# Experts in steps of 512, 256 and 128 slots, the down products two chunks behind the gates

## What was changed

- The block of 256 slots gives way to 128-slot units. There are 45 steps in nine groups; the steps of a group take 1, 4, 2, 4 and 4 units (128, 512, 256, 512, 512 slots), 135 units in all (17280 slots, where 71 steps of 256 were 18176).
- The plan on the chip deals each expert's units to the 27 steps of four, then what is left to the 9 steps of two and the 8 later steps of one. The very first step of one is always the first unit of expert 0. The plan has about three times as many small VectorE operations.
- Gate and up products take the step's 128, 256 or 512 slots as moving columns. Down products keep 256 moving columns and one set for each 128 slots. They are now issued chunk by chunk, two 128-row chunks of the hidden width behind the gates, and the last two chunks fall into the next step.
- Weights lie in memory, and are split, in four pieces of 1536 columns, each with the W1, W3 and W2 rows of two chunks. They are still split once in each step and fetched only where the buffer holds another expert.
- Token transposes write to one bank for each half of the width; the split tokens are held twice.

The plan's first and last operations, the semaphore arithmetic and the ScalarE side, which mirrors VectorE's, are cut from the diff below.

```diff
@@ -22,17 +22,22 @@
 CAP = -(-T * TOPK * 5 // (4 * NE))
 C = D // P
 FC = F // P
-BLK = 256
-JT = BLK // P
-EBLK = CAP // BLK
-STEPS = T * TOPK // BLK + NE - 1
-UNROLL = 4
-PAIRS = FC // 2
-PIECES = 6
-PIECE = 3 * C * F // PIECES
+BLK = 4 * P
+SIZES = (1, 4, 2, 4, 4)
+GROUPS = 9
+STEPS = GROUPS * len(SIZES)
+LOOP = 2 * len(SIZES)
+BIGS, MIDS, SMALLS = 3 * GROUPS, GROUPS, GROUPS - 1
+UNITS = CAP // P
+TABS = 5
+PIECES = 4
+COLS = F // PIECES
+PIECE = 6 * COLS
 TABLE_ROWS = NE * CAP + BLK
-assert EBLK * BLK == CAP and S == D == C * P and PIECE == F == FC * P
-CONSTANTS = 13
+BEHIND = 2
+assert UNITS * P == CAP and S == D == COLS == C * P and FC == 2 * PIECES
+assert BIGS * 4 + MIDS * 2 + SMALLS + 1 == T * TOPK // P + NE - 1
+CONSTANTS = 14
 TWO_ONES = float(np.array(0x3F803F80, np.uint32).view(np.float32))
 CLAMP = 10000.0
...
-        xeT_hi = sb("xeT_hi", [P, C, BLK], F32R)
-        xeT_lo = sb("xeT_lo", [P, C, BLK], F32R)
-        sg = [sb(f"sg{p}", [P, 2, BLK]) for p in (0, 1)]
-        hid = [sb(f"hid{p}", [P, 2, BLK]) for p in (0, 1)]
-        hid_hi = sb("hid_hi", [P, FC, BLK], F32R)
-        hid_lo = sb("hid_lo", [P, FC, BLK], F32R)
-        ye = [sb(f"ye{p}", [P, JT, D]) for p in (0, 1)]
+        w_raw = [w_raw0, sb("w_raw1", [P, PIECES, PIECE])]
+        w_hi = [w_hi0, sb("w_hi1", [P, PIECES, PIECE], F32R)]
+        w_lo = [w_lo0, sb("w_lo1", [P, PIECES, PIECE], F32R)]
+        xeT_hi = [sb(f"xeT_hi{p}", [P, C, BLK], F32R) for p in (0, 1)]
+        xeT_lo = [sb(f"xeT_lo{p}", [P, C, BLK], F32R) for p in (0, 1)]
+        sg = [sb(f"sg{p}", [P, BLK]) for p in (0, 1)]
+        hid = [sb(f"hid{p}", [P, BLK]) for p in (0, 1)]
+        hid_hi = [sb(f"hid_hi{p}", [P, BLK], F32R) for p in range(4)]
...
+        def act_steps(s):
+
+            return total(s, lambda k: int(size(k) > 1))
+
+        def chunk(s, f):
+
+            return s * FC + f
+
+        def own_split(j):
+
+            return {0: 2, 3: 3} if size(j - 1) < 4 else {}
+
+        def next_split(j):
+
+            return {1: {5: 0, 7: 1}, 2: {5: 0, 6: 1}, 4: {4: 0, 5: 1, 6: 2, 7: 3}}[size(j)]
+
+        def out_at(j, t):
+
+            return (t, 0) if size(j) == 2 else (t // 2, t % 2)
+
+        def take_at(s, j):
+
+            if s.i is None and s.first == 0:
+                return FC - 1
+            return 3 if size(j) < 4 else 5
+
+        def turn_at(s, j):
+
+            return take_at(s, j) if s.i is None and s.first == 0 else take_at(s, j) - 1
 
...
                 def step(s, j):
-                    more = exists(s, 1)
-                    early = 0 if s.i is None and s.first == 0 else PAIRS
-                    for f in range(PAIRS):
-                        if more and f < early:
-                            split_high(s + 1, j + 1, f)
-                        gate(s, f)
+                    for f in range(FC):
+                        if exists(s, -1) and f == BEHIND and size(j - 1) > 1:
+                            weigh_out(s - 1, j - 1)
+                        gate(s, j, f)
                         if f >= 1:
-                            hidden_high(s, f - 1)
-                    hidden_high(s, PAIRS - 1)
-                    if more:
-                        take_high(s + 1, j + 1)
-                        for n in range(early, PIECES):
-                            split_high(s + 1, j + 1, n)
-                    weigh_out(s, j)
+                            hidden_high(s, j, f - 1)
+                        elif exists(s, -1):
+                            hidden_high(s - 1, j - 1, FC - 1)
...
+                def deal(n, quota, width):
+
+                    tally(dve.tensor_tensor(jobs_to[:, :, :], upto[:, :, :],
+                                            jobs[:, n, :].unsqueeze(1).to_broadcast([P, NE, NE]), ALU.mult))
+                    tally(dve.tensor_tensor(spans[:, n, :], begin_at[:, n, 1:NE + 1], begin_at[:, n, 0:NE], ALU.subtract))
+                    after()
+                    tally(dve.tensor_reduce(last_job[:, n, :], jobs_to[:, :, :], AX.X, ALU.add))
+                    tally(dve.scalar_tensor_tensor(out=jumps[:, n, :], in0=jobs[:, n, :], scalar=-float(width),
+                                                   in1=spans[:, n, :], op0=ALU.mult, op1=ALU.add))
+                    after()
+                    tally(dve.tensor_tensor(past[:, 0:quota, :],
+                                            last_job[:, n, :].unsqueeze(1).to_broadcast([P, quota, NE]),
+                                            step_no[:, 0:quota].unsqueeze(2).to_broadcast([P, quota, NE]), ALU.is_le))
+                    after()
+                    tally(dve.tensor_tensor(past_jumps[:, 0:quota, :], past[:, 0:quota, :],
+                                            jumps[:, n, :].unsqueeze(1).to_broadcast([P, quota, NE]), ALU.mult))
+                    tally(dve.tensor_reduce(expert_f[:, n, 0:quota], past[:, 0:quota, :], AX.X, ALU.add))
+                    after()
+                    tally(dve.tensor_reduce(unit_f[:, n, 0:quota], past_jumps[:, 0:quota, :], AX.X, ALU.add))
+                    tally(dve.tensor_scalar(expert_f[:, n, 0:quota], expert_f[:, n, 0:quota], float(NE - 1), float(P),
...
+                def pass_on(n, quota, width, more):
+
+                    tally(dve.tensor_tensor(room[:, n, :], last_job[:, n, :], jobs[:, n, :], ALU.subtract))
+                    after()
+                    tally(dve.tensor_scalar(room[:, n, :], room[:, n, :], -1.0, float(quota), ALU.mult, ALU.add))
+                    after()
+                    tally(dve.scalar_tensor_tensor(out=used[:, n, :], in0=room[:, n, :], scalar=0.0, in1=jobs[:, n, :],
+                                                   op0=ALU.max, op1=ALU.min))
+                    after()
+                    tally(dve.scalar_tensor_tensor(out=begin_at[:, n + 1, 0:NE], in0=used[:, n, :], scalar=float(width),
+                                                   in1=begin_at[:, n, 0:NE], op0=ALU.mult, op1=ALU.add))
+                    tally(dve.tensor_tensor(room[:, n, :], jobs[:, n, :], used[:, n, :], ALU.subtract))
+                    after()
+                    tally(dve.scalar_tensor_tensor(out=jobs[:, n + 1, :], in0=room[:, n, :], scalar=2.0,
+                                                   in1=more[:, :], op0=ALU.mult, op1=ALU.add))
+                    after()
+
+                deal(0, BIGS, 4)
+                for src, dst in ((expert_f, expert_at), (unit_f, group_f)):
...
-                dve.wait_ge(plan_step, 13)
-                dve.scalar_tensor_tensor(out=group_f[:, :], in0=expert_f[:, :], scalar=float(EBLK), in1=block_f[:, :],
-                                         op0=ALU.mult, op1=ALU.add).then_inc(plan_step, 1)
-                dve.wait_ge(plan_step, 14)
-                dve.tensor_scalar(group_f[:, :], group_f[:, :], float(NE * EBLK), float(P), ALU.min, ALU.mult)\
-                    .then_inc(plan_step, 1)
-                dve.wait_ge(plan_step, 15)
-                dve.tensor_scalar(group_row[:, :], group_f[:, :], lane[:, 0:1], None, ALU.add)\
+                dve.tensor_scalar(group_row[:, 1:2], group_f[:, 0, 1:2], lane[:, 0:1], None, ALU.add)\
...
+                tally(dve.tensor_copy(group_f[:, :, 2], unit_f[:, 1, 0:MIDS]))
+                pass_on(1, MIDS, 2, ones_of)
+                deal(2, SMALLS, 1)
+                tally(dve.tensor_copy(expert_at[:, 1:GROUPS, 0], expert_f[:, 2, 0:SMALLS]))
+                tally(dve.tensor_copy(group_f[:, 1:GROUPS, 0], unit_f[:, 2, 0:SMALLS]))
+                after()
...
                 def step(s, j):
-                    more = exists(s, 1)
-                    early = 0 if s.i is None and s.first == 0 else PAIRS
-                    for f in range(PAIRS):
-                        if more and f < early:
-                            split_low(s + 1, j + 1, f)
-                        hidden(s, f)
+                    for f in range(FC):
+                        if exists(s, -1) and f == BEHIND:
+                            weigh_out(s - 1, j - 1)
+                        hidden(s, j, f)
                         if f >= 1:
-                            hidden_low(s, f - 1)
-                    hidden_low(s, PAIRS - 1)
-                    if more:
-                        take_low(s + 1, j + 1)
-                        for n in range(early, PIECES):
-                            split_low(s + 1, j + 1, n)
-                    weigh_out(s, j)
+                            hidden_low(s, j, f - 1)
+                        elif exists(s, -1):
+                            hidden_low(s - 1, j - 1, FC - 1)
+                        if exists(s, -1) and f in own_split(j):
...
             def turn(s, j):
 
                 b = j % 2
-                if not (s.i is None and s.first < 2):
-                    pe.wait_ge(xeT_lo_ready, (s - 1).value)
-                pe.wait_ge(xe_in[b], (half_of(s, b) * (JT * 16) + JT * 16).value)
-                for c in range(C):
-                    for t in range(JT):
```

(169 more changed lines are left out.)

246 lines of the change are left out of this document (149 added, 97 removed).

## The program it belongs to

```python
xe = jnp.zeros((E, cap + 1, D), x.dtype).at[experts, pos_safe].set(xf[tokens])[:, :cap]
h = jax.nn.silu(jnp.einsum('ecd,edf->ecf', xe, W1)) * jnp.einsum('ecd,edf->ecf', xe, W3)
ye = jnp.einsum('ecf,efd->ecd', h, W2)
yp = ye[experts, jnp.minimum(pos_safe, cap - 1)]
out = jnp.zeros((T, D), x.dtype).at[tokens].add(wk[:, None] * yp)   # T = 8192, E = 8, D = 256, f: 1024
```

## The kernel as it stood

| | before |
| --- | --- |
| median of 3 runs | 2171.53 us (2165.82 to 2173.53) |
| profiled execution | 2163.85 us, span 2162.1 us |
| granted TensorE clock, mean | 0.986 |
| PE busy | 2055.8 us (95%) |
| PEld (weight load) busy | 1844.0 us (85%) |
| DVE busy | 1628.9 us (75%) |
| ACT busy | 1286.3 us (59%) |
| POOL busy | 947.0 us (44%) |
| DMA | 192.10 MB, mean 89 GB/s |
| chain that ended last | PE 86%, DVE 5%, ACT 3%, issue 3% |

### Its profile

How to read it: one execution, slowest core, us unless ns; L and a number is a source line. 1 busy time by engine, 2 the same in 40 slices (tenths; PEclk the granted TensorE clock), 3 DMA queues, 4 the chain that set the end, 5 groups by cost and what they waited for, 6 DMA issues and landing times.

```text
span 2162.1 us, 50611 instructions
## 1 busy us (share of the span) xinstructions
PE 2055.8 (95%) x17460; PEld 1844.0 (85%) x17460; DVE 1628.9 (75%) x3322; ACT 1286.3 (59%) x2170; POOL 947.0 (44%) x914
## 2 busy tenths in 40 slices
PE   5899999999999998599999999999999999999998
PEld 4577777777777776499999999999999999999998
DVE  6788888888888886487777777777777777777775
ACT  2465656556665566366666666666666666666664
POOL 3233333433334341364455555554555444555552
PEclk8899999999999999799999999999999999999999
DMA  3466566655655653221412422314214133132210
GB/s 112 127 135 125 130 130 132 127 135 133 131 124 134 131 123 117 74 36 26 141 29 35 139 32 51 118 31 138 38 27 144 29 85 85 29 89 77 31 20 3
DMA packets 150558, 192.10 MB, mean 89 GB/s; under 512 B 35528, under 2 KB 131406, under 8 KB 148464
## 3 DMA queue, kind: packets, MB, share of 16 engines
q1 hardware_dynamic: 106752, 110.23, 22.4%
q0 software_dynamic: 43760, 81.27, 15.3%
HBM read 306.40 MB, written 60.85 MB: 170 GB/s over the span
## 4 chain that ended last, share of the span: by engine, by line
PE 86%; DVE 5%; ACT 3%; issue 3%; DMA 1%; SPq 1%; POOL 0%; DVEq 0%; ACTq 0%; POOLq 0%
PE bank L1407 21%; PE bank L1409 21%; PE bank L1408 21%; PE bank L1475 6%; PE bank L1414 6%; PE bank L1463 3%; PE bank L1446 3%; DVE mx L1017 2%; PE bank L1402 2%; PE bank L1593 1%; PE bank L1512 1%; DMA kst<-parts_rows 1%; ACT probs L778 1%; DVE xT_lo L1001 1%; PE bank L1485 1%
## 5 line engine op out<-in xcount | busy, mean ns | idle before, releaser
L1407 PE MATMUL bank<-xeT_hi,w_lo 128*128 128x256 f32 x2272 | 641.9, 283 | 2.4 <-DVE xeT_lo L1269 1.5
L1409 PE MATMUL bank<-xeT_hi,w_hi 128*128 128x256 f32 x2272 | 641.6, 282 | 0.0
L1408 PE MATMUL bank<-xeT_lo,w_hi 128*128 128x256 f32 x2272 | 641.1, 282 | 0.0
L1263 DVE TENSOR_TENSOR w_lo<-w_raw,w_hi 128x1024 fp32r<-128x1024 f32 x426 | 513.7, 1221 | 150.0 <-ACT w_hi L832 140.3
L832 ACT ACTIVATE w_hi<-w_raw 128x1024 fp32r<-128x1024 f32 x426 | 439.5, 1050 | 0.0
L1407 PEld LDWEIGHTS bank<-xeT_hi,w_lo 128*128 128x128 f32 x2272 | 432.2, 190 | 3.0 <-issue 1.9
L1408 PEld LDWEIGHTS bank<-xeT_lo,w_hi 128*128 128x128 f32 x2272 | 432.1, 190 | 0.0
L1409 PEld LDWEIGHTS bank<-xeT_hi,w_hi 128*128 128x128 f32 x2272 | 432.1, 190 | 0.0
L778 ACT ACTIVATE probs<-bank 128x512 f32<-128x512 f32 x512 | 297.4, 605 | 218.2 <-PE bank L1463 217.9
L1017 DVE TENSOR_REDUCE mx<-bank 128x2 f32<-128x512 f32 x512 | 342.9, 688 | 63.7 <-PE bank L1446 48.4
L1407 PE MATMUL bank<-w_hi,hid_lo 128*128 128x256 f32 x1136 | 326.4, 287 | 0.0
(11 more groups left out here) (174 smaller groups left out, 3476.3 us busy)
## 6 DMA issues: line engine op xcount, KB each, us to landing
kst<-parts_rows SPq DMA_DIRECT2D x384, 64.0 KB, 2.6
parts_rows<-qparts SPq DMA_DIRECT2D x32, 384.0 KB, 3.2
parts_rows<-kparts SPq DMA_DIRECT2D x32, 384.0 KB, 2.7
qst<-parts_rows SPq DMA_DIRECT2D x64, 192.0 KB, 3.0
x_tok<-in_x SPq DMA_DIRECT2D x32, 256.0 KB, 5.2
out_x<-x_tok SPq DMA_DIRECT2D x32, 256.0 KB
qst<-parts_rows SPq DMA_DIRECT2D x64, 128.0 KB, 3.1
y_rows<-y_tok SPq DMA_DIRECT2D x32, 256.0 KB, 2.2
```

The source lines that it names most:

```text
L1263: dve.tensor_tensor(piece(w_lo[b], n), piece(w_raw[b], n), piece(w_hi[b], n), ALU.subtract)\
L1407: pe.matmul(dst, st_lo, mv_hi, start=start, stop=False)
L1408: pe.matmul(dst, st_hi, mv_lo, start=False, stop=False)
L1409: return pe.matmul(dst, st_hi, mv_hi, start=False, stop=stop)
```

## Measured

The kernel needs nearly the same time, 0.46% less.

The changed kernel took 2160.47 us (median of 6 runs, 2157.68 to 2161.32) against 2170.22 us before (6 runs, 2165.82 to 2173.53): a ratio of 0.9954, 95% interval 0.994 to 0.9968. It is faster by some 10 us, half a percent, where 59 us were forecast. On another chip it took 2165.47 us against 2171.78 (ratio 0.9965, 0.9952 to 0.9979).

A forecast was written before the change was run, and what follows sets the result against it. TensorE was taken to bound the expert part: new steps of 886, 158 and 127 us sum to 1171, 71 us under the old 1242; with some 12 us given back, 2112 us was predicted, range 2088 to 2146.

The forecast's parts named there:

- TensorE bounds the expert part: Expert part, 1300 to 1700 us: TensorE busy for all 400 us, DVE for 301 and ACT for 254.
- 256 columns cost 0.119 us because of the weight load, so that 512 cost 0.214: Gate and up matmuls at full clock: weight load sets 0.119 us at 256 columns; 512 take 0.214, 128 about 0.115.
- One-unit steps cost 14.1 us each: Expert steps of 128 slots: 96 x 0.115 + 24 x 0.119 + 0.2 = 14.1 us, times 9 is 127.
- the sum: All expert steps: 886 us for 27 of four units, 158 for 9 of two, 127 for 9 of one; 1171.
- The first step at full clock: Start of the expert part: the first one-unit step counted like the other eight, at 14.1 us.
- Down products at 0.119 us: Down matmuls in every expert step, 256 moving columns: 0.119 us each, as before the change.
- Some 12 us given back by stalls, plan and end: Loss set against the saving: short stalls in one-unit steps, a longer plan, four scatters of about 1.5 us for two.
- The base of 1242 us (71 old steps of 17.5 us): Expert part before the change: 71 steps of some 17.5 us, 1242 us, from which the saving of 71 us was taken.
- The way that the prediction named to a slower kernel: Expert part: 512 columns at twice 0.119 us (62 us more), step waits about 3 us (135 more), near 2310; slower 0.05.

## Afterwards

### Why the prediction was wrong

The main cause of the measured outcome is TensorE's price of an fp32r matmul at each width, in a part of the kernel that TensorE bounds throughout. The change cut the columns by 4.9%, worth 61 us at the old price. But 7% of the slots (9 of 135 units) went into one-unit steps of 128 slots, whose 864 gate matmuls of 128 columns cost 0.121 us each on average (0.110 at full clock), as much as 256 columns (0.119), and this gave back 53 us. The 512-column matmuls, at 0.231 us, were only 3% cheaper for a column than those of 256, worth 20 us. Down products took 8.5 us more than at the old price and the end of the kernel 7.5. What is left is 10.9 us (18.4 us in the expert part, less 7.5). In the two traces 7.1 of them were lost to a later start of the expert part; the medians show 10 us.

- **TensorE bounds the expert part: right.** It is busy for 398.7 of 400 us in the middle, and DVE and ACT fell to 243 and 209 us without a gain.
- **256 columns cost 0.119 us because of the weight load, so that 512 cost 0.214: wrong, and the step that failed.** In a run with rows of 96 matmuls and no other engine at work, 128 and 64 columns show that a floor exists, but at 0.111 us. Above it the price goes by columns, 0.457 ns each. I had taken two readings for one. The 0.21 us of 256 columns at half clock was taken for the price of the columns and carried over to full clock, but there 64 and 128 columns cost 0.213 us as well, and at full clock an fp32r column costs some 10% more than the clock says. And 0.11 us between loads was near enough to 0.119 to be mistaken for it. With nothing else at work 512 columns took 0.234 us, so no contention is in it. In the kernel the term was 600.1 us where 2592 x 0.214 is 554.7: 45 us, by far the largest part of the miss.
- **One-unit steps cost 14.1 us each: right for the gates of eight of nine.** Their gates took 10.6 us each (84.6 over 8), for 11.0 in the sum. Widened to 256 columns they took only 7.1 us more in all.
- **The first step at full clock: missed.** The sum had 14.1 us for it. From its first transpose to the transposes of the next step it took 25.7 (906.4 to 932.1), with nine of its 24 down products still to come. Its 96 gate matmuls were 0.21 us apart at the granted clock of 0.50 (1.2 GHz), although TensorE was never idle between them. With 100 extra matmuls ahead that raised the clock, it fell again 3 us into the step. With 256 columns in this step alone the clock rose 6 us after its first transpose and the gates took 15.6 us for 20.0. Why the clock stays low or falls with 128 columns is open.
- **Down products at 0.119 us: short.** They took 401.3 us for 385.6: the low clock at the start, two returns of TensorE to the head of its loop at 1.3 us each, and a slightly higher distance than I read (0.121 before as well).
- **Some 12 us given back by stalls, plan and end: too little, and in the wrong place.** The end alone took 7.5 us more: two more scatters 1.85 us apart, and 3.3 us more behind the last one, since the last step now moves tokens (0.52 MB) where that of before moved none. Another 21 us above the sum lie in the down products and the one-unit gates. The plan's length held up nothing that the traces of the two kernels show: TensorE's one long wait at the start was for tokens, 16.1 us, and 17.6 before.
- **The base of 1242 us (71 old steps of 17.5 us) was low.** The 71 steps took 1255.4 us with their start, which made the forecast 13 us too pessimistic and hid part of the miss.
- **The way that the prediction named to a slower kernel: half of it came.** It had 512 columns at twice 0.119 us, 62 us more, and waits on weights or tokens in every step. The first came in the main: 0.231 us, and 45 of the 62 us. The second did not: after the first tokens TensorE waited for no DMA, with 30 MB more moved.

The forecast had 48 us too few: 45 from the price of 512 columns, 21 from other terms of the steps (16 in downs, 5 in the one-unit gates), 7.5 at the end, less the 12 set aside and the 13 of the low base.

### What to carry to other kernels

Read a matmul's price as a curve before choosing widths: two widths at full clock, and a floor from rows with few columns; the value at half clock did not tell the one at full clock here. With fp32r here, 256 columns are just above the floor, so 512 gain 3% and 128 save 8% for half the columns. Cutting padding with narrow steps pays where the bounding engine's price falls with the columns, and below 256 columns here it hardly did.

When a time and a trace disagree on which theory holds, add up the disputed instructions in the trace: the run with the wide matmuls cut in two was 35 us slower than the changed kernel, and only 19 of them were those matmuls.

### What the runs showed of the hardware

- fp32r matmuls at full clock, with no other engine at work: 0.234, 0.177, 0.118, 0.112 and 0.111 us apart for 512, 384, 256, 128 and 64 columns; bf16 0.216, 0.109 and 0.056 us for 512, 256 and 128.
- At the granted clock of 0.50, 64, 128 and 256 fp32r columns all cost 0.213 us and 512 cost 0.427: the floor is about twice that at 1.00 (0.111 us), and 256 columns lie on it.
- A busy TensorE does not ensure the high clock. It stayed at 1.2 GHz through 20 us of 128-column fp32r matmuls without a pause (910 to 930 us), and fell to 1.2 GHz 4 us into a row of 64 columns without a pause. Entered at 2.4 GHz, but just behind waits of 0.7 and 1.15 us, the first 128-column step saw it fall after 3 us. A row of 96 matmuls of 128 columns ran for 10.6 us at 2.4 GHz, though, and so did nearly all later one-unit steps, entered behind a four-unit step whose down products reach into them. What tells these cases apart was not tried.
- TensorE's return to the head of its loop cost 1.3 us, and about 4.9 with 576 more gate matmuls in the loop of ten steps; behind each of these longer ones the clock fell for 6.8 us, and once behind one of 1.6 us.
- Whether the attention part ends later for the change's sake stays open. It has one trace of before (899.3 us) against a start between 904.0 and 915.4 us in seven of the changed kernel and its variants.
